# A transformer block whose eight experts are computed for all tokens: routed experts in their place

## The chip, the cores and the metric

One core of one Trainium2 chip runs the whole block as one program. The metric is the time of the program in device microseconds. The kernel before took 678.12 us (median of 3 runs, 676.47 to 679.12).

## The reference

The input x is 4 batches of 512 tokens with 128 features, fp32. Two layers follow. The first (a gated cross-attention layer with an MLP) is not touched. The second layer-norms x and runs causal attention (8 heads of 128, 2 key/value heads, group-quantised weights, keys and values). With its result h:

```python
hn = rms(h, g2).reshape(T, D)
probs = jax.nn.softmax(hn @ w_gate.T, axis=-1)
tv, ti = jax.lax.top_k(probs, TOPK)              # 2 of 8 experts
tv = tv / jnp.sum(tv, axis=-1, keepdims=True)
rw = jnp.zeros((T, E)).at[jnp.arange(T)[:, None], ti].set(tv)
for e in range(E):                                # 8 experts, FFN = 448
    up = silu(hn @ qgroup(w1[e]).T) * (hn @ qgroup(w3[e]).T)
    moe = moe + rw[:, e:e + 1] * (up @ qgroup(w2[e]).T)
return h + moe
```

For each token six of the eight terms of the sum are zero. 2048 tokens times 2 experts are 4096 pairs of token and expert.

## The kernel before

Five queues (SyncE as SP for the DMAs, TensorE as PE, VectorE as DVE, ScalarE as ACT, GpSimd as POOL) each run a list written out by hand, in order, and wait for each other by semaphores. Nothing reorders them. There are three stages.

Setup (0 to some 160 us of the trace). The first layer runs for all batches, and beside it the weights are quantised: DVE finds ranges (L880, L881), ACT or POOL scales and rounds (L1313, L1590), DVE clips (L899), PE transposes four 128x128 tiles at a time (`weights_T`, L434), ACT reads them out of PSUM (L1326). Expert weights stay whole numbers: w1 and w3 have one scale for each of 28 slots of 128 rows of FFN, applied later by ACT and DVE.

Attention (some 160 to 455 us). A loop over 32 heads g (batch b = g // 8, head hs = g % 8) with a lag of 2 between scores and values. What prepares the next batch and what finishes the last one is hung into fixed heads: `post_H` (output projection, L596), `mean_square` (L1100), `post_hn` (POOL, L1711 and following), `post_T4`, `post_logits`, `route` (DVE, top two of eight, L1126 to L1156), `post_rwT`. POOL sums the rotated queries (`q_sum`, L1692) and scales the probabilities (`probs`, L1698). In the last two turns PE transposes w2 (`w2_T`, L701) and ACT and DVE split it into high and low part (L1398, L1037). SP writes the 8x512 routing weights to DRAM and loads them back to all partitions (RWB).

Dense experts (455.5 us to the end). For each batch 28 steps j, each a slot of 128 FFN rows, with tokens along the columns:

```python
for k, w in ((0, W1T), (1, W3T)):                 # gate_up, L761 and L762
    pe.matmul(dst, w[:, j, :], hnT_hi[...], start=True, stop=False)
    pe.matmul(dst, w[:, j, :], hnT_lo[...], start=False, stop=True)
```

Every product with an fp32 activation is made of a high and a low part in fp32r. A step is: 4 matmuls of 512 columns (`gate_up`), silu on ACT (L1533), the product on DVE (`step_C`, L1271), its high part on ACT (L1540), its low part on POOL (`split_lo`, L1751), and 3 matmuls (`down`, L780 to L782), or 6 in the 4 steps that two experts share. So a batch has 28 x 4 + 32 x 3 = 208 matmuls of 512 columns. DVE weighs each expert's 128x512 result with RWB and adds it (`weigh`, L1251 to L1257), then PE transposes the sum, `final` (L1264) adds it to X and SP stores the batch. `up_hi` and `up_lo` have 4 buffers, `up` and `silu` 2. The first batch is written out with the last batch's `post_*` work between its steps, the other three are a hardware loop (`Fori`).

## Time and profile before

| | |
|---|---|
| three runs | 679.12, 678.12, 676.47 us |
| span of the profiled execution, first to last instruction | 677.5 us |
| PE busy | 571.1 us, 84% (3150 matmuls) |
| DVE busy | 523.0 us, 77% |
| POOL busy | 410.6 us, 61% |
| ACT busy | 406.6 us, 60% |
| granted PE clock, mean | 0.935 |
| DMA engines busy, hardware queue | 7.9% |

The trace is one execution. A busy PE is not a PE at its peak: matmuls overlap, so that the distance of two starts (the pitch) and not the duration of one is what it costs. The busy share is an average over three stages which have different limits.

### The profile page before, as it was taken

What the parts mean: (1) busy time and instruction counts of PE and PEld (TensorE: products, weight loads), DVE (VectorE), ACT (ScalarE), POOL (GpSimd) and SP (SyncE); (2) the same over time, 40 slices, a digit from 0 to 9 for tenths busy, and PEclk for the clock granted to TensorE, in tenths of its full rate; (3) what the DMA queues carried; (4) which work ended last, traced back from release to release, by engine and by line L of the source; (5) the groups of instructions that cost most, each with busy time, mean ns of one, the idle gap of its engine ahead of it and who ended that gap; (6) DMA issues with size and microseconds to landing.
All of it is one profiled execution on the core that took longest, in us unless ns stands there. A gap on an engine that the chain in (4) does not pass through costs nothing.

```text
span 677.5 us, 10625 instructions
## 1 busy us (share of the span) xinstructions
PE 571.1 (84%) x3150; PEld 447.0 (66%) x3150; DVE 523.0 (77%) x1344; ACT 406.6 (60%) x902; POOL 410.6 (61%) x591
## 2 busy tenths in 40 slices
PE   3686799545988998889898899888889999999996
PEld 2556749433765786668676686676667777777774
DVE  7989985989798979798889988862466566666564
ACT  2553573234676756665768656664467677677673
POOL 2206815544469746875488658524467777777775
PEclk9886899866999998999989899969799999999999
DMA  8100202000000000000000000030000300300300
GB/s 326 63 0 2 109 1 110 0 0 1 0 2 1 1 2 1 0 2 1 2 1 0 1 1 2 1 126 1 1 2 1 139 2 0 139 0 0 139 0 15
DMA packets 6065, 20.32 MB, mean 30 GB/s; under 512 B 353, under 2 KB 4706, under 8 KB 4738
## 3 DMA queue, kind: packets, MB, share of 16 engines
q1 hardware_dynamic: 6018, 19.75, 7.9%
q8 instruction: 22, 0.36, 0.2%
q14 instruction: 25, 0.20, 0.1%
HBM read 18.64 MB, written 1.11 MB: 29 GB/s over the span
## 4 chain that ended last, share of the span: by engine, by line
DVE 28%; PE 26%; POOL 22%; ACT 12%; issue 9%; DMA 1%; SPq 0%; POOLq 0%; ACTq 0%; DVEq 0%
POOL up_lo L1751 17%; PE bank L596 4%; PE bank L648 4%; ACT probsT_hi L1456 4%; ACT probs L1442 3%; DVE neg_max L1067 3%; PE bank L532 2%; PE bank L666 2%; PE bank L434 2%; DVE bn_parts L830 1%; PE bank L761 1%; PE bank L683 1%; PE bank L762 1%; DVE q_sin L1059 1%; DVE probsT_lo L1085 1%
## 5 line engine op out<-in xcount | busy, mean ns | idle before, releaser
L1751 POOL TENSOR_TENSOR up_lo<-up,up_hi 128x512 fp32r<-128x512 f32 x112 | 148.1, 1325 | 65.5 <-ACT up_hi L1540 65.4
L1271 DVE SCALAR_TENSOR_TENSOR up<-bank,q_scale,silu 128x512 f32<-128x512 f32 x112 | 83.7, 749 | 74.0 <-POOL up_lo L1751 60.4
L1533 ACT ACTIVATE silu<-bank,q_scale 128x512 f32<-128x512 f32 x112 | 76.9, 688 | 61.7 <-PE bank L762 61.6
L1698 POOL TENSOR_SCALAR probs<-probs,inv_sum 128x512 f32<-128x512 f32 (+3 forms) x128 | 65.7, 531 | 67.7 <-DVE inv_sum L1075 67.7
L648 PE MATMUL bank<-kT,q_rope 128*128 128x256 f32 (+3 forms) x256 | 97.1, 476 | 11.3 <-ACT probs L1442 9.6
L1442 ACT ACTIVATE probs<-bank,neg_max 128x256 f32<-128x256 f32 (+3 forms) x128 | 67.1, 534 | 42.5 <-DVE neg_max L1067 42.4
L1085 DVE SCALAR_TENSOR_TENSOR probsT_lo<-bank,kv_scale,probsT_hi 128x512 fp32r<-128x512 f32 (+3 forms) x128 | 65.6, 542 | 23.3 <-ACT probsT_hi L1456 23.3
L1540 ACT ACTIVATE up_hi<-up 128x512 fp32r<-128x512 f32 x112 | 69.9, 624 | 8.5 <-DVE up L1271 8.5
L1456 ACT ACTIVATE probsT_hi<-bank,kv_scale 128x512 fp32r<-128x512 f32 (+3 forms) x128 | 64.6, 535 | 13.3 <-PE bank L666 13.0
L648 PEld LDWEIGHTS bank<-kT,q_rope 128*128 128x128 f32 x256 | 40.8, 197 | 29.1 <-ACT probs L1442 14.5
L1067 DVE TENSOR_REDUCE neg_max<-bank 128x1 f32<-128x256 f32 (+3 forms) x128 | 56.2, 480 | 1.6 <-PE bank L651 1.5
L633 PE MATMUL bank<-xnT_hi,wqT_int 128*128 128x256 f32 x128 | 38.2, 319 | 19.0 <-DVE q_sin L1059 18.6
L780 PE MATMUL bank<-up_hi,w2T_hi 128*128 128x512 f32 (+1 forms) x128 | 48.7, 432 | 5.0 <-POOL up_lo L1751 4.9
L666 PE MATMUL bank<-consts,probs 128*128 128x128 f32 x320 | 46.4, 277 | 5.0 <-POOL probs L1698 5.0
L1692 POOL TENSOR_TENSOR q_rope<-q_cos,q_sin 128x512 f32<-128x512 f32 x32 | 40.9, 1279 | 14.7 <-DVE q_sin L1059 14.5
L1578 POOL TENSOR_TENSOR rstd<-var_eps,minus_half 128x4 f32<-128x4 f32 x20 | 20.6, 1030 | 45.9 <-DVE var_eps L837 45.9
L761 PE MATMUL bank<-hnT_hi,w1T_int 128*128 (+1 forms) x112 | 46.8, 418 | 1.8 <-ACT rwT L1479 0.7
L633 PEld LDWEIGHTS bank<-xnT_hi,wqT_int 128*128 128x128 f32 x128 | 25.1, 196 | 33.3 <-issue 32.9
L782 PE MATMUL bank<-up_hi,w2T_lo 128*128 128x512 f32 (+1 forms) x128 | 45.7, 397 | 0.0
L781 PE MATMUL bank<-up_lo,w2T_hi 128*128 128x512 f32 (+1 forms) x128 | 45.6, 397 | 0.0
L683 PE MATMUL bank<-probsT_hi,v_int 128*128 128x256 f32 (+2 forms) x128 | 44.5, 359 | 0.1
L762 PE MATMUL bank<-hnT_lo,w3T_int 128*128 (+1 forms) x112 | 44.4, 397 | 0.0
(229 smaller groups left out, 1490.3 us busy)
## 6 DMA issues: line engine op xcount, KB each, us to landing
rw_bcast<-routing SPq DMA_DIRECT2D x4, 2048.0 KB, 7.1
raw_odd<-in_raw SPq DMA_DIRECT2D x2, 1792.0 KB, 10.6
raw_even<-in_raw SPq DMA_DIRECT2D x1, 1792.0 KB, 7.3
raw_even<-in_raw SPq DMA_DIRECT2D x1, 1280.0 KB, 10.4
pack<-in_pack SPq DMA_DIRECT2D x1, 1152.0 KB
x_res<-in_x SPq DMA_DIRECT2D x4, 256.0 KB, 3.7
rope<-in_rope SPq DMA_DIRECT2D x1, 1024.0 KB, 14.8
out<-x_res SPq DMA_DIRECT2D x4, 256.0 KB, 2.8
```

Source lines behind the costliest of these rows:

```text
L633: pe.matmul(bank[5][:, k:k + 256], w, xnT_hi[:, b, c], start=True, stop=False)
L648: pe.matmul(bank[bk][:, at:at + w], tok(Qr[:, g % 2, :], qt), kT[:, b % 2, h // REP, 0:w], start=True, stop=False)
L666: ins = pe.transpose(bank[bk][:, at + (qt - kt) * P:at + (qt - kt + 1) * P], block_of(qt, kt), ident)
L1067: ins = dve.tensor_reduce(nmx[:, g % 4, qt:qt + 1], bank[bk][:, at:at + (qt + 1) * P], AX_X, ALU.max, negate=True)
L1085: ins = dve.scalar_tensor_tensor(PTl[:, c:c + w], bank[bk][:, at:at + w], kvscl[:, v:v + 1], PTh[:, c:c + w].bitcast(F32), ALU.mult, ALU.s ...
L1271: dve.scalar_tensor_tensor(up[:, j % 2, :], bank[2 * gu_slot(j) + 1][:, :], qscl[:, Q_W3 + j:Q_W3 + j + 1], sil[:, j % 2, :], ALU.mult, AL ...
L1442: ins = act.activation(EB[:, g % 3, E_AT[qt]:E_AT[qt] + w], bank[bk][:, at:at + w], ACT.Exp, bias=nmx[:, g % 4, qt:qt + 1], accum_out=esum ...
L1456: ins = act.activation(PTh[:, c:c + w], bank[bk][:, at:at + w], ACT.Copy, scale=kvscl[:, v:v + 1])
L1533: act.activation(sil[:, j % 2, :], bank[2 * gu_slot(j)][:, :], ACT.Silu, scale=qscl[:, Q_W1 + j:Q_W1 + j + 1]).then_inc(silu_s, 1)
L1540: act.activation(up_hi[:, j % 4, :], up[:, j % 2, :], ACT.Copy).then_inc(uphi_s, 1)
L1698: ins = pool.tensor_scalar(e, e, rinv[:, g % 4, qt:qt + 1], 1.0, ALU.mult, ALU.mult)
L1751: pool.tensor_tensor(up_lo[:, j % 4, :], up[:, j % 2, :], up_hi[:, j % 4, :].bitcast(F32), ALU.subtract).then_inc(uplo_s, 1)
```

## The change

All four batches' loops of dense experts go. In their place tokens are sorted by expert.

- A row for each pair of token and expert (130 floats: hn, an id, the routing weight) goes by an indirect DMA of POOL to `sorted_rows` in DRAM. `send(b)` issues 8 of them (128 rows each) for a batch: for batches 0 to 2 in head 7 of the next batch, for batch 3 after the loop. The row's place comes from `post_rank` (a prefix count by 5 or 6 small matmuls on PE) and `slots` (DVE). POOL's `post_hn` writes hn twice, once for each of the two rows.
- Each expert has its own region of 2048 rows. When the last batch is ranked, DVE makes a table (some 12 small operations) with the expert and the first row of each of 39 tiles of 128 rows. 39 is the most that 4096 pairs in 8 lists can fill; the loop always runs 39 times. All 17408 rows are filled with an "unused" id at the start (10 DMAs, 9.05 MB).
- SP loads a tile's rows (`value_load` of the table into a register, then a DMA of 65 KB; 16 buffers). PE, again with a register from the table, picks the expert's weights: 3 matmuls of 448 columns for the gate, 2 for the up product, tokens now on the partitions, then 4 transposes (`up_T`), then for 4 chunks one matmul of 256 and one of 128 columns (`down`). ACT makes silu and the high part, DVE the product (with the routing weight), the low part and the sum of the two halves of the result (`moe_row`). POOL stores the 128 result rows of each tile by one indirect DMA (`store_row`), each at its token.
- After all 39 tiles SP loads for each batch its two rows a token, DVE adds them to X, SP stores.
- To be addressed by a register weights carry their scales: POOL dequantises w1 (28 operations, `dequant(Q_W1, FT)`) before PE transposes it, and DVE keeps its low part; w3's scales go into w2 (`w2_scale` on DVE, then the high part on ACT, and the low part on POOL, `w2_lo`).
- The last batch's `post_H` to `slots` now come before the first tile and no longer between the steps of the first batch. hn is transposed in fp32 without a split; the routing weights' way through DRAM (`post_rwT`, RWB) goes.

```diff
+GROUPS = ((0, 1, 2, 3),)
+ROW = D + 2
+ROW_ID, ROW_W = D, D + 1
...
+        self.tiles = (slots + E_ * (P - 1)) // P
+        self.rows = E_ * self.tokens + (self.tiles - slots // P + 1) * P
...
+            for i in range(MT):
+                g = MG[GROUP_OF[i]]
+                if i == g.tile0:
+                    for b in g.batches:
+                        sp.wait_ge(sent_s[b], 16 * 2 * NT)
+                    sp.wait_ge(tbl_s, GROUP_OF[i] + 1)
+                if i == 0:
+                    sp.wait_ge(qcs_s, 2 * G)
+                    sp.wait_ge(qk_s, 3 * G)
+                if i >= HT_N:
+                    sp.wait_ge(sc_s[(i - HT_N) % Y_N], 16 * ((i - HT_N) // Y_N + 1))
+                row = sp.value_load(TBL[0:1, 1, i:i + 1], min_val=0, max_val=SORT_ROWS - P)
+                sp.dma_start(HT[:, i % HT_N, :], sorted_rows[bass.ds(row, P), :]).then_inc(ht_s[CHUNK_OF[i][0] % HT_SEMS], 16)
...
+            tokens = moe_rows.rearrange("(k b t p) d -> b p k t d", k=2, b=B, p=P)
+            for b in range(B):
+                last = MG[B_GROUP[b]].tile0 + MG[B_GROUP[b]].tiles
+                for n in range(Y_N):
+                    sp.wait_ge(sc_s[n], 16 * len(range(n, last, Y_N)))
+                if b >= 2:
+                    sp.wait_ge(fin_s, b - 1)
+                for k in range(2):
+                    sp.dma_start(YL[:, b % 2, k, :, :], tokens[b, :, k, :, :]).then_inc(yl_s[b % 2], 16)
+                if b:
+                    sp.wait_ge(fin_s, b)
+                    sp.dma_start(out[b - 1].rearrange("(t p) d -> p t d", p=P),
+                                 X[:, (b - 1) * NT:b * NT, :]).then_inc(out_s, 16)
+            sp.wait_ge(fin_s, B)
...
-                    if q in (Q_WKV, Q_WO, Q_WO + 4):
-                        pe.wait_ge(qdeq_s, 1)
+                    if Q_WKV <= q < Q_W3:
+                        pe.wait_ge(qdeq_s, 1 + (q >= Q_W1))
...
+                pe.matmul(bank[6][:, 0:w], LT[:, :], picked, start=True, stop=False)
+                for n in range(1, NT):
+                    pe.matmul(bank[6][:, n * E_:w], ONES[:, :], picked[:, 0:w - n * E_], start=False, stop=False)
+                ins = pe.matmul(bank[6][:, 0:w], ONES[:, :], SEEN[:, 0 if first else b, :].unsqueeze(1)
+                                .to_broadcast([P, NT, E_]), start=False, stop=True)
...
+            def tile_T(q):
+                first, n = CHUNKS[q]
+                pe.wait_ge(ht_s[q % HT_SEMS], 16 * sum(m for _, m in CHUNKS[q % HT_SEMS:q + 1:HT_SEMS]))
+                misc_free(hTlo_s, q + 1)
+                for i in range(first, first + n):
+                    ins = pe.transpose(bank[6][:, (i - first) * P:(i - first + 1) * P], HT[:, i % HT_N, 0:D], ident)
+                ins.then_inc(hTt_s, 1)
...
+            def gate_up(i):
+                q, j = CHUNK_OF[i]
+                pe.wait_ge(hTlo_s, q + 1)
+                if i >= 2:
+                    pe.wait_ge(silu_s, i - 1)
+                if i == MG[GROUP_OF[i]].tile0:
+                    pe.wait_ge(tbl_s, GROUP_OF[i] + 1)
+                e = pe.value_load(TBL[0:1, 0, i:i + 1], min_val=0, max_val=E_ - 1)
+                experts[i] = e
+                hi, lo = (a[:, q % 2, j * P:(j + 1) * P] for a in (hT_hi, hT_lo))
+                w1, w1l, w3 = (a[:, :, :].rearrange("p j c -> p (j c)")[:, bass.ds(e * FFN, FFN)]
+                               for a in (W1T, W1T_lo, W3T))
+                dst = bank[2 * (i % 2)][:, 0:FFN]
+                pe.matmul(dst, hi, w1, start=True, stop=False)
+                pe.matmul(dst, lo, w1, start=False, stop=False)
+                pe.matmul(dst, hi, w1l, start=False, stop=True).then_inc(gate_s, 1)
+                if i >= 2:
+                    pe.wait_ge(up_s, i - 1)
+                dst = bank[2 * (i % 2) + 1][:, 0:FFN]
+                pe.matmul(dst, hi, w3, start=True, stop=False)
+                pe.matmul(dst, lo, w3, start=False, stop=True).then_inc(upmm_s, 1)
...
+            def up_T(i):
+                pe.wait_ge(up_s, i + 1)
+                if i >= 3:
+                    pe.wait_ge(y_s, i - 2)
+                transpose_tiles(up_bank(i), lambda c: up[:, i % 2, c * P:(c + 1) * P]).then_inc(upT_s, 1)
+            def down(i):
+                pe.wait_ge(ulo_s, i + 1)
+                for c in range(EC):
+                    hi, lo = (a[:, i % 2, c * P:(c + 1) * P] for a in (uT_hi, uT_lo))
+                    w = experts[i] * (EC * 2 * D) + c * 2 * D
+                    both = lambda first, last: pe.matmul(up_bank(i)[:, 0:2 * D], hi, W2T[:, bass.ds(w, 2 * D)],
+                                                         start=first, stop=last)
+                    if c < EC - 1:
+                        both(c == 0, False)
+                    pe.matmul(up_bank(i)[:, 0:D], lo, W2T[:, bass.ds(w, D)], start=False, stop=False)
+                    if c == EC - 1:
+                        both(False, True).then_inc(y_mm, 1)
...
-            with pe.Fori(1, B) as b:
-                for j in range(FT):
-                    gate_up(b, j)
-                    if j < 3:
-                        down(b - 1, FT - 3 + j)
-                    else:
-                        down(b, j - 3)
-                    if j == 5:
-                        moe_T(b - 1)
-            for j in range(FT - 3, FT):
...
+            for n in range(MT + 2):
+                for q in range(1, len(CHUNKS)):
+                    if CHUNKS[q][0] == n + 2:
+                        tile_T(q)
+                if n < MT:
+                    gate_up(n)
+                if 0 <= n - 1 < MT:
+                    up_T(n - 1)
+                if n >= 2:
+                    down(n - 2)
...
-                for ins in w2_parts(k, upper, lambda rows, dst, src: dve.tensor_tensor(
-                        w2v(W2T_lo, rows, dst), src, w2v(W2T_hi, rows, dst).bitcast(F32), ALU.subtract)):
...
+            def w2_scale(n):
+                dve.wait_ge(w2t_s, n + 1)
+                if n >= 2:
+                    dve.wait_ge(w2lo_s, n - 1)
+                dve.tensor_tensor(w2tmp[:, n % 2, :, :].rearrange("p c (m a) -> p c a m", a=2),
+                                  w2_bank(n)[:, :].rearrange("p (c a m) -> p c a m", a=2, m=64),
+                                  S3[:, n, :].unsqueeze(2).unsqueeze(3).to_broadcast([P, EC, 2, 64]),
+                                  ALU.mult).then_inc(w2s_s, 1)
...
+                dve.tensor_tensor(ZR[:, b % 2, :, :, ROW_W], Lg[:, 6, :, 0:2],
+                                  Lg[:, 9, :, 0:1].to_broadcast([P, NT, 2]), ALU.mult)
+                dve.tensor_copy(ZR[:, b % 2, :, :, ROW_ID].bitcast(I32), IDS[:, b, :, :])
...
+                own.step(dve.tensor_tensor(RANK[:, :].rearrange("p (t e) -> p t e", e=E_),
+                                           bank[6][:, 0:w].rearrange("p (t e) -> p t e", e=E_),
+                                           ECAP[:, n, :].unsqueeze(1).to_broadcast([P, NT, E_]), ALU.add))
+                own.wait()
+                own.step(dve.tensor_tensor(RANK2[:, :, :, :].rearrange("p k t e -> p k (t e)"),
+                                           Lg[:, 11:13, :, :].rearrange("p k t e -> p k (t e)"),
+                                           RANK[:, :].unsqueeze(1).to_broadcast([P, 2, w]), ALU.mult))
+                own.wait()
+                with nc.allow_low_precision("one of the eight terms is not zero, and it is a whole number"):
+                    dve.tensor_reduce(SLOT[:, b % 2, :, :], RANK2[:, :, :, :], AX_X, ALU.add).then_inc(slot_s, 1)
...
+            def up_rows(i):
+                dve.wait_ge(silu_s, i + 1)
+                dve.wait_ge(upmm_s, i + 1)
+                if i >= 2:
+                    dve.wait_ge(upT_s, i - 1)
+                dve.scalar_tensor_tensor(up[:, i % 2, 0:FFN], bank[2 * (i % 2) + 1][:, 0:FFN],
+                                         HT[:, i % HT_N, ROW_W:ROW_W + 1], sil[:, i % 2, :],
+                                         ALU.mult, ALU.mult).then_inc(up_s, 1)
+            def upT_lo(i):
+                dve.wait_ge(uhi_s, i + 1)
+                dve.tensor_tensor(uT_lo[:, i % 2, :], up_bank(i)[:, :], uT_hi[:, i % 2, :].bitcast(F32),
+                                  ALU.subtract).then_inc(ulo_s, 1)
+            def moe_row(i):
+                dve.wait_ge(y_mm, i + 1)
+                if i >= Y_N:
+                    dve.wait_ge(sc_s[i % Y_N], 16 * (i // Y_N))
+                dve.tensor_reduce(Y[:, i % Y_N, :], up_bank(i)[:, 0:2 * D].rearrange("p (a d) -> p d a", a=2),
+                                  AX_X, ALU.add).then_inc(y_s, 1)
...
+            for b in range(B):
+                dve.wait_ge(yl_s[b % 2], 32 * (b // 2 + 1))
                 dve.wait_ge(hx_s, b + 1)
-                xb = X[:, bass.ds(b * NT, NT), :]
-                dve.scalar_tensor_tensor(xb, tiles(bank[7]), tgate[:, 1:2], xb, ALU.mult, ALU.add)\
+                own.step(dve.tensor_tensor(YL[:, b % 2, 0, :, :], YL[:, b % 2, 0, :, :], YL[:, b % 2, 1, :, :],
+                                           ALU.add))
+                own.wait()
+                xb = X[:, b * NT:(b + 1) * NT, :]
+                dve.scalar_tensor_tensor(xb, YL[:, b % 2, 0, :, :], tgate[:, 1:2], xb, ALU.mult, ALU.add)\
                    .then_inc(fin_s, 1)
...
+            def silu(i):
+                act.wait_ge(gate_s, i + 1)
+                if i >= 2:
+                    act.wait_ge(up_s, i - 1)
+                act.activation(sil[:, i % 2, :], bank[2 * (i % 2)][:, 0:FFN], ACT.Silu).then_inc(silu_s, 1)
+            def upT_hi(i):
+                act.wait_ge(upT_s, i + 1)
+                if i >= 2:
+                    act.wait_ge(y_mm, i - 1)
+                act.activation(uT_hi[:, i % 2, :], up_bank(i)[:, :], ACT.Copy).then_inc(uhi_s, 1)
...
+            dequant(Q_W1, FT, qdeq_s)
...
+                for k in range(2):
+                    for t in range(NT):
+                        n = b * NT + t
+                        ins = pool.tensor_scalar(ZR[:, b % 2, t, k, 0:D], Hres[:, n, :], rms_t[:, 1, n:n + 1], 1.0,
+                                                 ALU.mult, ALU.mult)
...
+            def send(b):
+                pool.wait_ge(slot_s, b + 1)
+                pool.wait_ge(hn2_s, b + 1)
+                if b == 0:
+                    pool.wait_ge(filled_s, 16 * FILLS)
...
+                        pool.indirect_dma_start(
+                            sorted_rows, bass.IndirectOffsetOnAxis(SLOT[:, b % 2, k, t:t + 1], 0),
+                            ZR[:, b % 2, t, k, :], None).then_inc(sent_s[b], 16)
...
+            def w2_lo(n):
+                pool.wait_ge(w2hi_s, n + 1)
+                pool.tensor_tensor(w2_part(n, 1), w2tmp[:, n % 2, :, :], w2_part(n, 0).bitcast(F32), ALU.subtract)\
+                    .then_inc(w2lo_s, 1)
...
-            def split_lo(b, j):
-                pool.wait_ge(uphi_s, b * FT + (j + 1))
-                pool.tensor_tensor(up_lo[:, j % 4, :], up[:, j % 2, :],
-                                   up_hi[:, j % 4, :].bitcast(F32), ALU.subtract).then_inc(uplo_s, 1)
...
+            def store_row(i):
+                pool.wait_ge(y_s, i + 1)
+                pool.indirect_dma_start(
+                    moe_rows, bass.IndirectOffsetOnAxis(HT[:, i % HT_N, ROW_ID:ROW_ID + 1].bitcast(U32), 0),
+                    Y[:, i % Y_N, :], None, bounds_check=2 * B * S - 1, oob_is_err=False)\
+                    .then_inc(sc_s[i % Y_N], 16)
+            post_hn(B - 1)
+            send(B - 1)
+            for i in range(MT):
+                store_row(i)
```

## Rows read from the trace of the kernel before

**Rows 1.** The page, part 4: the chain that ended last, by engine.

```profile
DVE 28%; PE 26%; POOL 22%; ACT 12%; issue 9%; DMA 1%; SPq 0%; POOLq 0%; ACTq 0%; DVEq 0%
```

**Rows 2.** Busy time by stage: us, busy (instructions) per engine, clock, DMA share, GB/s.

```profile
440.00:460.00 20.00, 16.98 (x121) 15.01 (x122) 11.66 (x30) 13.58 (x34) 4.15 (x10) 0.74 0.29 107
...
515.00:569.00 54.00, 54.00 (x239) 42.02 (x238) 34.91 (x50) 38.29 (x64) 41.75 (x33) 1.00 0.12 45
```

**Rows 3.** The chain in order of time (start, us, what), starts of two passes.

```profile
573.31 2.09 issue
...
621.34 2.13 issue
```

**Rows 4.** Tile up_lo: min/median/max ns, first and last start, forms.

```profile
L1751 POOL TENSOR_TENSOR up_lo<-up,up_hi x112: 1261/1292/1754, 460.4 to 669.1; 128x512 fp32r<-128x512 f32 x112
```

**Rows 5.** Groups of instructions 480 to 660 us: busy us, mean ns, idle before.

```profile
L1271 DVE SCALAR_TENSOR_TENSOR up<-bank,q_scale,silu 128x512 f32<-128x512 f32 x101 | 75.6, 749 | 59.7 <-POOL up_lo L1751 50.9 <-ACT silu L1533 8.8
L1533 ACT ACTIVATE silu<-bank,q_scale 128x512 f32<-128x512 f32 x101 | 69.5, 688 | 51.8 <-PE bank L762 51.7
...
L1255 DVE TENSOR_TENSOR weighted<-bank,rw_bcast 128x512 f32<-128x512 f32 x25 | 17.0, 681 | 0.0
```

**Rows 6.** Timeline (start us, us, engine, line, op) of PE, attention stage.

```profile
303.35 0.28 PE L683 MATMUL bank<-probsT_hi,v_int 128*128 128x256 f32 x1
303.46 0.28 PE L684 MATMUL bank<-probsT_lo,v_int 128*128 128x256 f32 x1
...
304.33 1.04 PE L666 MATMUL bank<-consts,probs 128*128 128x128 f32 x8
```

**Rows 7.** Timeline, DVE's reduction of one PSUM bank.

```profile
42.58 0.69 DVE L955 TENSOR_REDUCE xmx<-bank 128x16 f32<-128x512 f32 x1 [1.67 <-PE bank L483]
```

**Rows 8.** Timeline of the first microseconds, SP's DMA issues.

```profile
1.19 2.07 SPq L396 DMA_DIRECT2D x_res<-in_x  x4
...
6.00 1.23 SPq L403 DMA_DIRECT2D mask<-in_mask  x1
```

**Rows 9.** DMA issues: line, engine, count, KB each, median us to landing.

```profile
out<-x_res SPq DMA_DIRECT2D x4, 256.0 KB, 2.8
consts<-in_cst SPq DMA_DIRECT2D x1, 86.0 KB, 2.0
```

**Rows 10.** The page, part 5: POOL's power over 128x4.

```profile
L1578 POOL TENSOR_TENSOR rstd<-var_eps,minus_half 128x4 f32<-128x4 f32 x20 | 20.6, 1030 | 45.9 <-DVE var_eps L837 45.9
```

**Rows 11.** Timeline of the setup.

```profile
80.72 9.51 DVE L899 TENSOR_SCALAR raw_odd<-raw_odd,q_tmp,q_hi 128x128 f32<-128x128 f32 x28
...
99.45 9.74 POOL L1590 TENSOR_SCALAR raw_even<-raw_even,q_inv 128x128 f32<-128x128 f32 x28 [16.23 <-DVE q_tmp L874]
...
109.83 0.89 DVE L830 BATCH_NORM_STATS2 bn_parts<-bank 128x6 f32<-128x128 f32 x4 [10.48 <-PE bank L546]
```

**Rows 12.** Timeline of POOL around head 7 of batch 1.

```profile
298.13 0.41 POOL L1685 TENSOR_SCALAR v_int<-kv_y 128x256 fp32r<-128x256 f32 x1
300.98 2.06 POOL L1698 TENSOR_SCALAR probs<-probs,inv_sum 128x512 f32<-128x512 f32 x4 [2.45 <-DVE inv_sum L1075]
```

**Rows 13.** Timeline, from the last heads to the first dense steps.

```profile
444.76 1.73 POOL L1643 TENSOR_SCALAR h_res<-x_res,rstd,rms_tmp 128x128 f32<-128x128 f32 x4
...
455.70 0.60 ACT L1465 ACTIVATE oT<-bank 128x512 f32<-128x512 f32 x1 [1.83 <-PE bank L684]
...
462.99 3.81 PE L596 MATMUL bank<-woT,oT 128*128 128x128 f32 x32 [0.87 <-DVE h_res L1094]
...
470.10 1.41 POOL L1711 TENSOR_SCALAR z_norm<-h_res,rms_tmp 128x128 f32<-128x128 f32 x4
```

**Rows 14.** Timeline, the last batch's logits and routing.

```profile
476.44 0.59 PE L612 MATMUL bank<-consts,hnT_hi 128*128 128x8 f32 x2 [0.55 <-DVE hnT_lo L1110]
...
487.42 0.18 DVE L1126 TENSOR_REDUCE router<-router 128x4 f32<-128x32 f32 x1
...
490.92 0.19 DVE L1156 TENSOR_TENSOR router<-router 128x32 f32<-128x32 f32 x1
```

565 lines of the change are left out of this document (290 added, 275 removed).

## Prediction

> **What bounds the kernel now.** I read the page's chain first: no engine owns it [rows 1]. The busy time by stage then splits it. In the dense stage from 515 us on PE is busy all the time at the full clock, 54.00 us for 239 matmuls (0.226 us each), while DVE, ACT and POOL are busy 35 to 42 us [rows 2]. The chain shows where a pass of the hardware loop begins: 573.31 and 621.34, so a batch takes 48.03 us, and 208 matmuls in it are 0.231 us each [rows 3]. The chain names POOL's up_lo there, but it only keeps pace: 28 of its 1.29 us [rows 4] are 36 us. So the dense stage is bound by PE's columns, and that is what the change cuts: 4 x 208 x 512 = 426,000 columns now; afterwards 39 tiles x (5 x 448 + 5 x 128 + 4 x 384) = 172,000. Against this, a chain that is now spread through the first batch will stand bare before the first tile, and DMAs enter it.
>
> The interval that is replaced starts with ACT's last read of a head's output, 455.70 + 0.60 = 456.3 us [rows 13], and ends at 677.5: 221.2 us.
>
> **One tile in steady state.** Matmuls of 256 columns are 0.12 us apart, eight transposes take 1.04 us of which the last alone is some 0.27, so 0.11 each [rows 6]. Between 0.12 for 256 and 0.231 for 512, 448 columns are 0.20. PE: 5 x 0.20 = 1.02; 5 transposes 0.55; down 4 x 0.12 and four of 128 columns. These have no row. Lower bound: 0.11, the pitch of a transpose, which loads as many weights. Upper bound: 0.23, an fp32 product of 128 columns (32 records in 3.81 us, two a product [rows 13]). I take the lower one for the sum, 0.44, since the loads of weights are equal. Sum 2.5 us, at most 3.0. DVE: the product 0.749 x 448/512, some 0.68, the low part 0.68, a quarter of a 512-column read for the tile 0.19 [rows 5], the reduction of 256 columns, 0.69 for 512 [rows 7] so some 0.42: 1.97. ACT: silu 0.62, high part 0.62, 0.17: 1.4. PE is the bound on paper. But each tile is a chain through four engines, up_T(i) waits for moe_row(i-2), every fourth turn puts another 0.7 us on ACT and DVE, and PE reads a register. The upper end is PE's 3.0 and the whole of such a turn's 0.7 unhidden, 3.7; the lower is 2.5. No row is nearer to one end, so I take the middle, 3.05 us, rounded down. 39 x 3.05 = 119 us (98 to 144).
>
> **DMAs.** No POOL DMA is in this trace. Issue on SP: 2.07 us for 4, and 1.23 for the mask's 128 short rows [rows 8]. POOL's own cheapest operation whose time is not in its elements is the power of 128x4, 1.03 us [rows 10]. So an indirect DMA of 128 rows holds POOL between 0.5 us and 2.5 us (two of the 1.29 [rows 4]); I take 1.1, nearest to the power. Landing 2.0 us for 86 KB, 2.8 for 256 KB [rows 9]; I take 2.0. A value_load on SP has no row either; with its DMA I take 0.95 (0.5 to 1.5).
>
> **Setup, +1.2 us** (-1 to +5). POOL's 28 dequantisations, 9.7 us by the same operation at 99.45, fit between DVE's clip (ends 90.2) and that row, before which POOL idles 16.23 us: POOL is free at 100.0, PE needs w1 at 100.5. The seven low parts (7 x 0.68 = 4.8) fall where DVE idles 10.48 us before 109.83 [rows 11]. If DVE were late there, all seven would count. About nine small constants after DVE's first quantisation stand on its path: 1.2. The fills are behind all loads and need some 30 us of DMA time; raw w3 is asked for only at 76 us.
>
> **Attention, +6 us** (-2 to +30). DVE, PE and ACT stay about even per batch (a split and three small operations go, seven come). POOL gets 1.4 us of copies and three times 8 indirect DMAs. Head 7 of batch 1 leaves it idle 2.45 us between 298.54 and 300.98 [rows 12]; behind the sends stand the values of the next batch and `probs`, for which PE waits two turns later, some 4 us of slack. 8.8 - 2.45 - 4 is some 2 us a send.
>
> **w2 and the bare chain.** w2_scale(n) waits for w2_lo(n-2) on POOL, which gets there only after `hidden`, 444.76 + 1.73 [rows 13]. Eight rounds at some 1.45 us, of which the last `probsT_hi`, scores and `read_o` are behind four: the last read of o moves from 456.3 to some 460.1, **+3.8** (0 to 8). From there, each step from the row that it has now (those without a row here are from the same timeline): post_H 7.6 for 64 records (3.81 for 32) plus 0.9 for a clock that was 0.74 before [rows 2, 13], 8.5; add 0.9; mean square 1.4; power 1.5; hn 1.4 [rows 13]; transposes 1.0 and copy 0.8; logits 1.8, half of what twice as many products take from 476.44 on; maximum, exp 1.0; routing 3.6, as 487.42 to 491.11 [rows 14]; rank 0.8; slots 1.1. **23.8** (19 to 30). Eight sends 8.8 and landing 2.0: **10.8** (6 to 22); the table (some 3 us of DVE) is hidden behind them. Four tile loads, 3.8 of issue and 2.0 of landing, transposes, high and low part 2.5: **8.3**. Then the 39 tiles, **119**. After the last gate: silu, product, transposes, high, low, down, row, 4.5; the last store 3.1: **7.6**. Then the return: two loads, 1.0 of issue and 3.2 of landing, two DVE operations 1.5; batches 2 and 3 load only once the buffers are free, 3.5 to 4 us each; out 0.4 + 2.8: **16.5** (12 to 20).
>
> **Sum.** 3.8 + 23.8 + 10.8 + 8.3 + 119 + 7.6 + 16.5 = 189.8, in place of 221.2: 31.4 less. With +1.2 and +6 it is 24.2 us less than the span: 653.3. The median of the runs is 0.6 above the span: **654 us**.
>
> **Rivals.**
> 1. The indirect DMA is dear. 32 of them stand on the path (8 bare, 24 in POOL's full attention stage); 24.2/32 = 0.76, so from 1.86 us each the kernel is slower than before. At 2.1: 654 + 32 = 686. For it: POOL's time for one and the same shape goes from 1261 to 1754 ns [rows 4], so something slows it. Against: POOL idles in the bare chain, and nothing else uses it in the loop. The Trainium skill, SBUF — State Buffer, "Who interferes with whom", speaks against the change here: DVE's two-port operations keep GpSimd from writing the descriptors of its own DMAs. By that rule the sends in attention, where DVE is busy nearly all the time, would be the dear ones, and this rival the likelier; the spread of up_lo is in line with it. 0.14.
> 2. The loop is bound by waits: PE's register load is in its in-order queue and is not hidden, and the chain adds to it. Priced by the other end, 3.7 us a tile: 654 + 39 x 0.65 = 679, no change; the loss begins at 3.67. For it: at the start of a pass PE's chain has 2.09 us of "issue" [rows 3]. Against: PE may run ahead over 1 us of `down`. The Trainium skill, DMA: Bandwidth & Descriptors, "Latency and other measured facts", puts the floor of a register load at some 600 ns: 39 x 0.6 would be an estimated 23 us, about this rival. 0.16.
> 3. PE's count holds: 2.6 us a tile, and the sends cost attention nothing. 654 - 17.6 - 6 = 630. For it: in the dense stage PE reaches its count to a per cent [rows 2]. 0.20.
> That the change does not do what it says can hardly be: the loop has 39 turns whatever the tokens.
> My forecast, 640 to 668: 0.50.
>
> **Numbers.** Likeliest 654; its own range 640 to 668. The 8 in 10 range goes from 622 (below rival 3) to 690 (rival 1 with a little more). About 0.5% (3.4 us) is what can be told from no change. Faster: 0.50 + 0.20 and a little of rival 2, 0.72. Same: 0.07, out of rival 2. Slower: 0.14 and the rest of rival 2, 0.21.
>
> **What would show it.** Starts of silu 3.05 us apart with PE nearly always busy at the full clock confirm the tile; if they are 3.5 or more, the wait before PE's first gate matmul tells rival 2, and a lower granted clock would go with it. The gap between the last attention matmul and the first of the tiles should be some 44 us, of which the sends are 11. Heads 0 of batches 2 and 3, after a send, should be 2 us later. PE's transposes of w1 should still start at some 100 us. A last tile 20 us before the end shows the return. Wrong I am above all if an indirect DMA is not near 1.1 us, or if the 128-column matmuls cost 0.23: that alone is 39 x 0.48 = 19 us.

## The result and the profile after

The changed kernel takes **661.31 us** (median of four runs, 661.0 to 662.3) beside 678.49 us of the kernel before on the same chip: a ratio of 0.9745, 95% interval 0.9724 to 0.9767. That is 2.55% faster. Its profiled execution has a span of 659.2 us, at a mean granted clock of 0.861 where it was 0.935. Forecast were 654 us, with 640 to 668 as the likeliest case's own range.

The page of the changed kernel: busy time by engine, the granted clock in 40 slices, and the chain of work by engine, which answers to [rows 1].

```profile
PE 483.4 (73%) x2979; PEld 400.0 (61%) x2979; DVE 484.5 (73%) x1335; ACT 316.5 (48%) x755; POOL 358.4 (54%) x605
...
PEclk9886989965998999888899977989758559999995
...
PE 38%; DVE 30%; POOL 14%; issue 8%; ACT 6%; DMA 3%; SPq 1%; POOLq 0%; DVEq 0%; ACTq 0%
...
L1895 POOL DMA_INDIRECT sorted_rows<-z_norm_hn_rows,slot x32 | 31.6, 988 | 25.1 <-issue 15.2
```

The change saves work, and PE's share of the span falls from 84% to 73%. The clock dips for some five slices (7 5 8 5 5) at 461 to 544 us, at the end of attention and before the tiles; from 511 to 527 us PE is busy only 0.43 us. And POOL's indirect DMAs, which did not exist before, are 31.6 us of busy time and stand on the chain.

Now the stretch of the tiles and the one between (busy time by stage; the columns are those of [rows 2], with ACT's and POOL's as the fourth and fifth pair):

```profile
500.00:560.00 60.00, 26.76 (x167) 24.25 (x166) 22.25 (x75) 12.48 (x21) 18.78 (x25) 0.69 0.13 35
560.00:620.00 60.00, 60.00 (x436) 57.15 (x435) 45.44 (x80) 31.06 (x55) 23.70 (x25) 1.00 0.16 47
```

From 560 us on PE is busy all the time at the full clock, as in the dense stage of [rows 2]: the loop of tiles is as PE-bound as what it replaced. The starts of silu run from 541.19 to 634.55, 38 steps of 2.457 us. One ordinary tile on PE (timeline: start, us, engine, line, operation):

```profile
572.04 0.36 PE L865 MATMUL bank<-w1T_hi,tile_hnT_hi 128*128 x1
572.25 0.36 PE L866 MATMUL bank<-w1T_hi,tile_hnT_lo 128*128 x1
...
572.85 0.37 PE L872 MATMUL bank<-w3T_int,tile_hnT_lo 128*128 x1
573.05 0.60 PE L505 MATMUL bank<-consts,up 128*128 128x128 f32 x4
573.41 0.36 PE L885 MATMUL bank<-w2T_hi_lo,upT_hi 128*128 x1
573.61 0.22 PE L889 MATMUL bank<-w2T_hi_lo,upT_lo 128*128 x1
573.67 0.34 PE L885 MATMUL bank<-w2T_hi_lo,upT_hi 128*128 x1
573.84 0.22 PE L889 MATMUL bank<-w2T_hi_lo,upT_lo 128*128 x1
...
574.41 0.60 PE L847 MATMUL bank<-consts,tile_rows 128*128 128x128 f32 x4
574.77 0.45 PE L865 MATMUL bank<-w1T_hi,tile_hnT_hi 128*128 x1
```

Five products of 448 columns take 1.01 us (572.04 to 573.05), four transposes 0.36, the eight products of down 1.00 (a pair of 256 and 128 columns 0.23), together 2.37; four transposes for the next chunk, 0.36 every fourth tile, make 2.46. There is no gap for the register load.

Attention is where the time goes that the forecast did not expect. From here on, head n is the stretch from one start of DVE's reciprocal `inv_sum` to the next, counted from 0 (batch 1's rows are post-processed in the heads of batch 2, and so on). Heads 13 to 15, busy time by stage, of the kernel before:

```profile
283.60:291.20 7.60, 7.19 (x41) 5.27 (x41) 7.41 (x17) 4.86 (x14) 6.38 (x12) 1.00 0.00 0
291.20:300.72 9.52, 7.76 (x49) 5.66 (x47) 9.25 (x41) 5.59 (x15) 7.07 (x14) 1.00 0.01 3
300.72:308.05 7.33, 6.52 (x44) 5.35 (x42) 7.07 (x17) 4.68 (x14) 4.61 (x8) 1.00 0.00 1
```

and of the changed kernel:

```profile
283.10:294.19 11.09, 7.36 (x40) 5.57 (x40) 10.62 (x42) 4.86 (x14) 7.67 (x14) 0.90 0.00 1
294.19:306.40 12.21, 9.49 (x51) 7.38 (x50) 7.14 (x20) 4.79 (x14) 9.00 (x11) 0.68 0.09 29
306.40:320.05 13.65, 7.97 (x40) 6.53 (x40) 7.38 (x17) 5.58 (x16) 9.31 (x17) 0.87 0.04 15
```

24.45 us have become 36.95. Three things can be seen. Routing (DVE's 41 or 42 instructions) is now in head 13, not in head 14, and makes it 11.09 us. Head 14 takes 12.21 us with no engine busy in it for more than 9.5, at a granted clock of 0.68 (1 is the full 2.4 GHz, 0.5 half of it). Head 15 holds the rest of the sends. They stand so on POOL (timeline; in brackets the idle time before and what ended it):

```profile
299.20 1.24 POOL L1895 DMA_INDIRECT sorted_rows<-z_norm_hn_rows,slot  x1 [1.42 <-DVE slot L1287]
300.74 0.96 POOL L1895 DMA_INDIRECT sorted_rows<-z_norm_hn_rows,slot  x1 [0.30 <-issue]
...
307.06 0.96 POOL L1895 DMA_INDIRECT sorted_rows<-z_norm_hn_rows,slot  x1 [0.30 <-issue]
310.02 0.96 POOL L1895 DMA_INDIRECT sorted_rows<-z_norm_hn_rows,slot  x1 [2.00 <-issue]
...
313.70 2.06 POOL L1860 TENSOR_SCALAR probs<-probs,inv_sum 128x512 f32<-128x512 f32 x4
```

One every 1.27 us, and the eighth 1.7 us later than that: a block holds POOL 11.8 us, from 299.20 to 310.98. `probs` of the next head, four rows of value operations behind it, starts only at 313.70, and PE's longest wait in these heads is for it:

```profile
315.81 1.97 PE L754 MATMUL bank<-consts,probs 128*128 128x128 f32 x8 [5.16 <-POOL probs L1860]
```

### The profile page after: what moved, and what is told of

Read it like the earlier page. It is cut to its first block, busy times and chain, and to the rows that moved or that the text cites. A ratio compares the mean times of both kernels' runs of the same rounds, so it can differ in the third digit from the quotient of the medians.

```text
span 659.2 us, 10234 instructions
## 1 busy us (share of the span) xinstructions
PE 483.4 (73%) x2979; PEld 400.0 (61%) x2979; DVE 484.5 (73%) x1335; ACT 316.5 (48%) x755; POOL 358.4 (54%) x605
## 4 chain that ended last, share of the span: by engine, by line
PE 38%; DVE 30%; POOL 14%; issue 8%; ACT 6%; DMA 3%; SPq 1%; POOLq 0%; DVEq 0%; ACTq 0%
PE bank L736 5%; POOL sorted_rows L1895 5%; PE bank L505 4%; PE bank L885 3%; PE bank L671 3%; DVE neg_max L1173 3%; PE bank L754 3%; PE bank L603 2%; DVE bn_parts L920 2%; ACT probsT_hi L1614 2%; DVE probsT_lo L1191 2%; POOL probs L1860 2%; ACT probs L1600 2%; PE bank L889 2%; DVE z_norm_hn_rows L936 1%
## 5 line engine op out<-in xcount | busy, mean ns | idle before, releaser
L1940 POOL DMA_INDIRECT moe_out<-moe_rows,tile_rows x39 | 38.4, 984 | 75.0 <-DVE moe_rows L1421 74.1
L754 PE MATMUL bank<-consts,probs 128*128 128x128 f32 x320 | 50.4, 294 | 24.0 <-POOL probs L1860 24.0
L754 PEld LDWEIGHTS bank<-consts,probs 128*128 128x128 f32 x320 | 38.5, 151 | 29.7 <-POOL probs L1860 25.7
L1854 POOL TENSOR_TENSOR q_rope<-q_cos,q_sin 128x512 f32<-128x512 f32 x32 | 40.9, 1277 | 14.5 <-DVE q_sin L1165 14.4
L1737 POOL TENSOR_TENSOR rstd<-var_eps,minus_half 128x4 f32<-128x4 f32 x20 | 20.5, 1027 | 45.6 <-DVE var_eps L927 45.6
L885 PE MATMUL bank<-w2T_hi_lo,upT_hi 128*128 x156 | 45.1, 341 | 0.3 <-DVE upT_lo L1414 0.2
L1895 POOL DMA_INDIRECT sorted_rows<-z_norm_hn_rows,slot x32 | 31.6, 988 | 25.1 <-issue 15.2
L772 PE MATMUL bank<-probsT_lo,v_int 128*128 128x256 f32 (+2 forms) x128 | 41.4, 343 | 0.0
L1408 DVE SCALAR_TENSOR_TENSOR up<-bank,tile_rows,silu 128x448 f32<-128x448 f32 x39 | 26.6, 682 | 17.6 <-ACT silu L1694 13.0
L1163 DVE SCALAR_TENSOR_TENSOR q_cos<-bank,q_scale,rope 128x256 f32<-128x256 f32 x64 | 30.4, 475 | 10.9 <-PE bank L722 10.6
L1694 ACT ACTIVATE silu<-bank 128x448 f32<-128x448 f32 x39 | 21.2, 544 | 29.5 <-PE bank L867 29.5
L722 PE MATMUL bank<-xnT_lo,wqT_int 128*128 128x256 f32 x128 | 35.2, 295 | 0.0
```

The costliest lines, as they stand in the source:

```text
L754: ins = pe.transpose(bank[bk][:, at + (qt - kt) * P:at + (qt - kt + 1) * P], block_of(qt, kt), ident)
L772: ins = pe.matmul(dst, w, PTl[:, c], start=False, stop=(kt == NT - 1))
L885: both = lambda first, last: pe.matmul(up_bank(i)[:, 0:2 * D], hi, W2T[:, bass.ds(w, 2 * D)], start=first, stop=last)
L1895: pool.indirect_dma_start(sorted_rows, bass.IndirectOffsetOnAxis(SLOT[:, b % 2, k, t:t + 1], 0), ZR[:, b % 2, t, k, :], None).then_inc(sen ...
```

## The experiments

All changes are against the changed kernel unless they name another. Three lengths from each trace go with the medians: heads 13 to 15, heads 8 to 30 (start of head 8 to start of head 31), and from there to the start of ACT's last read of a head's output. They leave out what lies ahead of head 8, which differs by up to 2.6 us between these traces (it starts at 234.24 us in e2 and at 236.86 in e1). Each length is that of one trace.

| kernel | heads 13–15 | heads 8–30 | head 31 to last read | median us |
|---|---|---|---|---|
| before | 24.45 | 207.6 | 13.8 | 678 |
| after | 36.95 | 232.3 | 25.0 | 661.3 |
| e1, no early sends | 31.1 | 219.9 | 16.9 | 639.6 |
| e2, sends spread | 31.0 | 224.1 | 16.9 | 646.1 |
| e3, scratch 2048 | 35.3 | 231.8 | 23.5 | 657.5 |
| e8, e2 + ranks later | 28.1 | 218.3 | 16.9 | 638.1 |
| e9, e8 + routing in head 7 | 24.7 | 212.9 | 18.1 | 635.3 |
| e12, e9 without early sends | 24.7 | 206.1 | 16.9 | 628.6 |
| e6, e9 + scratch + buffers | 24.7 | 211.9 | 18.1 | 629.7 |

**e1: no sends in attention.**

```diff
-                if 1 <= b <= B - 1 and hs == H - 1:
-                    send(b - 1)
```

(and the waits for those sends; the return reads the last batch's rows four times.)

> Leaves out the 24 indirect DMAs that send the rows of batches 0 to 2 (so only the last batch's rows reach the sorted list; the return reads the last batch's rows for every batch); the loop still has its 39 tiles. The copies of hn, the ranks, slots and all else of the change stay. Theory A (the sends, issued as blocks of eight, hold POOL for 11.7 us each and what is queued behind them, values, probs and q_sum, holds attention): DVE's lateness of 25 to 33 us at the end of attention goes, so 661.3 - 31 = about 630 us (626 to 635), and the head that starts 12.0 us late after the first send starts within 2 us of the kernel before. Theory B (the rest of what each batch got: seven small DVE operations, the rank products, the second copies): only the issue itself goes, under 10 us, so 652 us or more, and head 16 is still over 6 us late.

Measured: 639.55 us, ratio to before 0.9435 [0.9402, 0.9467]. 21.8 us less, where theory A said 31 and B under 10. Neither holds alone. The last two lengths of the table show where the 24 sends cost: two blocks 12.4 us between heads 8 and 31, the third, which has the low parts of w2 behind it, 8.1; together 20.5. But heads 8 to 30 still take 12.3 us more than before. What is left in heads 13 to 15 is this, in e1's timeline, first of PE, then of DVE:

```profile
295.07 0.55 PE L722 MATMUL bank<-xnT_hi,wqT_int 128*128 128x256 f32 x1 [3.32 <-DVE q_sin L1166]
...
298.24 0.19 PE L707 MATMUL bank<-seen,ones 128*128 128x32 bf16 x1
301.21 1.09 PE L506 MATMUL bank<-consts,kv_y 128*128 128x128 f32 x4 [2.78 <-DVE slot L1286]
```

```profile
300.85 0.22 DVE L1286 TENSOR_REDUCE slot<-rank_picked 128x8 uint32<-128x64 f32 x1
304.98 0.48 DVE L1164 SCALAR_TENSOR_TENSOR q_cos<-bank,q_scale,rope 128x256 f32<-128x256 f32 x1 [3.91 <-PE bank L723]
```

PE puts the rank products into bank 6 (L707) and wants the same bank for the key transposes right behind (L506). It waits until DVE, which has two row maxima, the products of the next q and 1.3 us of w2's range to do first, has computed the slots. Then DVE waits 3.91 us for PE. Both wait in turn, and the first row shows a second wait, 3.32 us behind routing. The clock adds to it. In the changed kernel's trace the eight products behind these key transposes take 2.43 us (299.77 to 302.20, granted clock 0.52), and the same eight of the next head 1.37 (308.62 to 309.99, clock 1.00).

**e2: the same sends, one per head.**

```diff
-                if 1 <= b <= B - 1 and hs == H - 1:
-                    send(b - 1)
+                if 1 <= b <= B - 1 and hs == H - 1:
+                    send(b - 1, 0, 1)
+                if 2 <= b <= B - 1 and hs < H - 1:
+                    send(b - 2, hs + 1, 1)
...
+            send(B - 2, 1, 2 * NT - 1)
```

> All 32 sends stay, but those of batches 0 and 1 are issued one per head (the first in head 7, where the block stood, the others in the seven heads behind it); of batch 2 the first stands in head 7 and seven behind POOL's last low parts of w2, where it idles. Theory A (it is the block that hurts, as attention has slack on POOL in every head that 1.3 us fit into): almost all of e1's gain comes back, 631 to 638 us. Theory B (POOL's total time counts: each of the 24 costs its 1.27 us wherever it stands, less the three long waits of the eighth): 655 to 661 us.

Measured: 646.06 us, 0.9519 [0.9492, 0.9545]: 15.3 us less than the block order, and 6.5 more than with no sends. Theory A's 631 to 638 missed, since it put all of attention's loss on the sends; but of the 21.8 us that they cost as blocks, spreading gives back 15.3. The part behind head 31 is as short as without sends (16.9 us): the seven moved behind the low parts of w2 are nearly free there (POOL comes 0.5 us late to the work behind them).

**e3: more descriptor scratch.**

```diff
-    nc = _bacc.Bacc(..., dynamic_dma_scratch_size=1024)
+    nc = _bacc.Bacc(..., dynamic_dma_scratch_size=2048)
```

> The only edit: the descriptor scratch of POOL's DMAs is 2048 bytes a partition in place of 1024. Theory C (the eighth send in a row waits 1.9 us in place of 0.3 because the ring has room for seven DMAs of 128 rows, and must wait for the first to be done): the eighth issues 0.3 us behind the seventh, four times 1.6 us = 6 us less: 655 us. Theory D (the wait is of something else, a count of DMAs in flight or the first's landing): 661 us and the same 1.9 us before the eighth.

Measured: 657.53 us, 0.9696 [0.9669, 0.9724]; 3.8 us less, not 6. The last two sends of the last block, timeline of POOL, first in the changed kernel:

```profile
524.45 0.96 POOL L1895 DMA_INDIRECT sorted_rows<-z_norm_hn_rows,slot  x1 [0.30 <-issue]
527.32 0.96 POOL L1895 DMA_INDIRECT sorted_rows<-z_norm_hn_rows,slot  x1 [1.91 <-issue]
```

then with 2048:

```profile
521.57 0.96 POOL L1895 DMA_INDIRECT sorted_rows<-z_norm_hn_rows,slot  x1 [0.30 <-issue]
522.83 0.96 POOL L1895 DMA_INDIRECT sorted_rows<-z_norm_hn_rows,slot  x1 [0.30 <-issue]
```

The long wait of the eighth is gone in all four blocks, so it was room in the scratch, as theory C has it. But the first send of a row is not what the eighth waits for: in the changed kernel the first landed at 302.84 us, the seventh at 309.43, and the eighth starts 0.6 us behind that, as in every other case (526.74 and 527.32 in the last block). Nor is it always the eighth of a row. In e2 the seventh of a row of seven waits:

```profile
483.31 0.96 POOL L1894 DMA_INDIRECT sorted_rows<-z_norm_hn_rows,slot  x1 [0.30 <-issue]
486.30 0.98 POOL L1894 DMA_INDIRECT sorted_rows<-z_norm_hn_rows,slot  x1 [2.03 <-issue]
```

It is the 24th send of the program; with 1024 the 8th, 16th, 24th and 32nd are the ones that can wait, each until the send ahead of it has landed, and e2's 8th and 16th, alone in their heads, do not. What it is in the scratch that turns over every eighth send was not tested.

In each of the last two blocks the wait's removal is worth 1.6 us; there POOL is the path. In the first two it shortens heads 15 and 23 by 1.8 us each, but heads 16, 19 and 24 are 1.2, 1.0 and 0.9 us longer, and heads 8 to 30 gain only 0.5. Head 16, busy by stage, in the changed kernel:

```profile
320.05:328.48 8.43, 8.43 (x51) 6.48 (x49) 8.04 (x22) 5.61 (x16) 5.47 (x11) 1.00 0.00 1
```

with 2048:

```profile
317.74:327.34 9.60, 9.60 (x52) 6.95 (x51) 8.24 (x22) 5.72 (x16) 5.52 (x11) 0.92 0.00 1
```

PE is busy all the time in both, and the clock is 0.92 in place of 1.00 (0.83 and 0.93 in heads 19 and 24). So a gain ahead of a head can be lost in it to a lower clock; why the clock fell there was not tested.

**e7 and e10: the register load, doubled and left out.**

```diff
                 e = pe.value_load(TBL[0:1, 0, i:i + 1], ...)
-                experts[i] = e
+                experts[i] = pe.value_load(TBL[0:1, 0, i:i + 1], ...)
```

> PE loads the expert's number into a register a second time in each tile, ahead of its gate and up products. Theory E (the load is hidden behind the products already queued): the starts of silu stay 2.455 us apart and the time within 2 us of 661.3. Theory F (my second rival: a register load stands bare in PE's queue, and the 2.455 us hold one): each tile grows by that load's price, 0.3 to 0.6 us, so 673 to 685 us.

Measured: 669.09 us, 0.9868 [0.9842, 0.9895]; starts of silu 2.614 us apart. Neither theory: a second load costs 0.157 us a tile, 6.1 us over the 39 of the 7.8 us by which the time grew, where E said nothing and F 0.3 or more. That left open whether the first one costs the same:

```diff
-                e = pe.value_load(TBL[0:1, 0, i:i + 1], ...)
+                e = i % E_
```

> Leaves out PE's register load: tile i takes expert i mod 8, a constant. With e7 this measures the disputed wait of my second rival. If the one load a tile is hidden (a tile is at PE's own count, and only the second load of e7 showed in part), the starts of silu stay 2.45 us apart and the time is 661 (within 1.5 us). If a load costs what e7's second one did, 0.16 us, they are 2.30 us apart and the time is 655.

Measured: 660.87 us, 0.9746 [0.9716, 0.9776]; starts of silu 2.462 us apart, as with the load (2.457). One load a tile is hidden behind the products that PE has queued; only a second one shows. Where PE has nothing queued it does show: from the last slots to the first silu e10 takes 24.13 us, the changed kernel 25.10 and e7 25.86, so the very first load costs 1.0 us, once. It is part of the 2.58 us of "issue" ahead of PE's first gate product, which are 1.61 in e10.

**e8: the ranks behind the other products.** e2 with PE's order in head 7 changed:

```diff
-                    {4: post_T4, 5: post_logits, 7: post_rank}.get(...)(b - 1)
+                    {4: post_T4, 5: post_logits}.get(...)(b - 1)
...
                     pv(g - LAG)
+                if 1 <= b < B and hs == H - 1:
+                    post_rank(b - 1)
```

> e2 (the spread sends, 646.1 us) with one more edit: in head 7 PE issues the rank products behind the products of probabilities and values instead of ahead of the transposes of the next batch's keys. What e1 and e2 left open is why attention still ends some 14 us late without any block of sends. Theory G (a handoff over bank 6: PE's key transposes wait 2.8 us a batch until DVE, late in its own head, has read the ranks; DVE then waits 3.9 us for the products behind them, and PE's clock falls to 0.68): most of the 6 us that batches 1 and 2 each lose there goes, so 634 to 639 us and a head 14 that takes 8 to 9 us in place of 12.2. Theory H (it is the amount of new DVE work and its place in head 6): under 3 us, 643 us or more.

Measured: 638.08 us, 0.9399 [0.9350, 0.9448]: 8.0 us less than e2 by the medians and 5.8 less in heads 8 to 30 of the traces, as theory G has it, with no work removed. Waits of PE and of DVE from 285 to 325 us (for what: us in all, times, longest), first of e2, PE then DVE:

```profile
PE bank L721 <- DVE q_sin L1165: 3.6, 2, 3.3
PE bank L505 <- DVE slot L1287: 2.7, 1, 2.7
...
DVE q_cos L1163 <- PE bank L722: 3.9, 1, 3.9
```

and of e8:

```profile
PE bank L721 <- DVE q_sin L1167: 3.6, 2, 3.3
PE bank L505 <- DVE xnT_lo L1123: 0.5, 1, 0.5
...
DVE rank L1280 <- PE bank L706: 1.0, 1, 1.0
```

PE's wait for the slots is gone, and DVE's 3.9 us too; it waits 1.0 us for the ranks instead. (PE's 5.2 us for `probs` came of the block of sends and are gone in e2 already.) Head 14 takes 9.24 us in place of 12.1, a little over the 8 to 9 of theory G. The wait for `q_sin`, behind routing, stays.

**e9: routing back in head 7.** Ranks and slots follow in head 0 of the next batch, the sends in the eight heads behind.

```diff
-                    {5: post_logits, 7: slots}.get(...)(b - 1)
-                if 1 <= b < B and hs == 6:
-                    route(b - 1)
+                    {5: post_logits, 7: route}.get(...)(b - 1)
...
+                if 2 <= b <= B and hs == 0:
+                    slots(b - 2)
```

> As e8, and routing goes back to head 7, where the kernel before has it; rank products and slots follow in head 0 of the next batch, and the sends are spread over the eight heads behind that (those of batch 2 all behind POOL's last low parts of w2). If the move of routing from head 7 to head 6, beside the clips of the keys, costs anything of its own (PE waits 3.3 us for DVE's q_sin there, 1.3 us in the kernel before), this is 2 to 6 us faster than e8: 630 to 635 us, and head 31 starts within 5 us of the kernel before. If the place does not matter, it equals e8 within 1.5 us.

Measured: 635.25 us, 0.9360 [0.9328, 0.9393], 2.8 us less than e8 (the intervals overlap). In the traces heads 8 to 30 are 5.4 us shorter, heads 13 to 15 are within 0.3 us of the kernel before, the granted clock of head 14 is 1.00, after 0.68 in e1 and 0.75 in e8, and PE waits 1.3 us for `q_sin` in place of 3.3. The edit moves routing and the ranks at once, so the share of each in this gain is not shown. Some is given back behind head 31: the last send of batch 1 stands there (18.1 us beside 16.9), and the eight of batch 2 hold POOL behind the last read, so that its next work, the last batch's `post_hn`, comes 1.0 us late:

```profile
478.22 0.96 POOL L1896 DMA_INDIRECT sorted_rows<-z_norm_hn_rows,slot  x1 [1.91 <-issue]
479.25 0.20 POOL L1869 TENSOR_SCALAR rms_tmp<-rms_tmp 128x4 f32<-128x4 f32 x1
```

Head 31 starts 6.1 us later than before, not within 5.

**e12: e9 without its early sends.**

> e9 (635.3 us) without its 24 sends of batches 0 to 2 (so only the last batch's rows reach the sorted list; the return reads the last batch's rows for every batch). It closes the account of attention: e1 took the sends out where they stood as blocks, this takes them out where they are spread. If spread sends are free, as POOL idles somewhere in nearly every head, the time is within 1 us of e9, 634 to 636. If each still costs its 1.3 us in the heads in which POOL is busy over 90% (in e9's trace head 20, of 10.19 us with 9.64 busy, and head 27, of 12.03 us with 11.04), two or three of them a batch, it is 3 to 6 us faster: 629 to 632.

Measured: 628.60 us, 0.9261 [0.9237, 0.9285]: 6.7 us less than e9. So spread sends are not free: 24 of 1.27 us are 30 us of POOL's time, and 6.7 get through. (In the traces it is 6.7 us in heads 8 to 30, 1.3 from there to the last read and 1.0 behind it; e12's is 1.3 us later at head 8, so the medians may show too little.) Heads 20 and 27 of e9 (busy by stage; POOL's is the last pair before the clock):

```profile
346.83:357.02 10.19, 7.67 (x42) 5.79 (x42) 6.91 (x18) 6.18 (x19) 9.64 (x18) 0.88 0.02 7
412.01:424.04 12.03, 7.78 (x41) 6.16 (x41) 6.95 (x18) 6.58 (x19) 11.04 (x20) 0.86 0.03 11
```

and of e12:

```profile
347.19:356.81 9.62, 7.72 (x47) 5.76 (x46) 6.63 (x17) 6.04 (x19) 9.30 (x18) 1.00 0.01 2
...
409.66:420.30 10.64, 7.65 (x38) 5.95 (x38) 6.72 (x18) 6.57 (x19) 8.93 (x18) 0.84 0.00 0
```

In these heads POOL is over 90% busy with its sends, and they grow by 0.6 and 1.4 us. Heads 19, 21 and 29 grow by 1.2, 1.0 and 1.5 us, at granted clocks of 0.86, 0.94 and 0.79 where e12 has 1.00; what of that is POOL's time and what the clock's was not measured apart. With no early send, the ranks late and routing in head 7, heads 8 to 30 take 206.1 us beside 207.6 before: on balance nothing else of the change costs attention anything. Head by head it does: head 27 is 1.8 us longer than before, heads 10 and 18 are 1.1 shorter.

**e5: a buffer for each load of the return.** Batches 2 and 3 use the space of the rotary tables, and the stores of `out` now stand behind all the loads.

```diff
+        YL2 = ROPE[:, :, :].rearrange("p (s k) (t d) -> p s k t d", s=2, t=NT)
...
-                if b >= 2:
-                    sp.wait_ge(fin_s, b - 1)
```

> The eight loads of the return all have a buffer of their own (two batches' in the space of the rotary tables, dead by then), so none waits until DVE has freed one. If the 16.3 us of the return are a chain of load, sum and next load, the last sum starts 5 us earlier: about 656 us. If the loads share the queues' rate so that the eighth lands no earlier (2 MB), under 2 us: 660.

Measured: 659.77 us, 0.9729 [0.9701, 0.9757], 1.5 us less by the medians, with overlapping intervals; the span is 2.2 less. That is near the second expectation (under 2 us) and not the first (5). The last sum of two rows, DVE's timeline, in the changed kernel:

```profile
655.00 0.69 DVE L1450 TENSOR_TENSOR moe_tokens<-moe_tokens 128x512 f32<-128x512 f32 x1 [1.25 <-DMA moe_tokens<-moe_out]
```

in e5:

```profile
646.72 0.69 DVE L1447 TENSOR_TENSOR moe_tokens<-moe_tokens 128x512 f32<-128x512 f32 x1 [6.87 <-DMA moe_tokens<-moe_out]
649.03 0.69 DVE L1447 TENSOR_TENSOR moe_tokens<-moe_tokens 128x512 f32<-128x512 f32 x1 [0.83 <-DMA moe_tokens<-moe_out]
...
652.82 0.69 DVE L1447 TENSOR_TENSOR rope<-rope 128x512 f32<-128x512 f32 x1 [0.55 <-DMA rope<-moe_out]
```

DVE still waits for a DMA before each sum, though all are under way: the loads land some 2 us apart, two of 256 KB each. So 2.2 us of the return went on waiting for a free buffer; the time of the transfers themselves stays.

**e6: what helped, together.** e9's order, the scratch of 2048 and e5's buffers.

> A kernel that computes everything, with the edits that helped: e9's order (635.3 us), the descriptor scratch of 2048 bytes (e3) and a buffer for each load of the return (e5). Of e3's four waits of 1.6 us only those of a block of eight that lies on the path are left, that of the last batch: -1.6. e5 gave 1.5 to 2.2: together 631 to 632 us, a ratio of 0.93 to the kernel before. If the two lie on the same slack it stays at 633 or more.

Measured: **629.66 us**, 0.9278 [0.9254, 0.9302]. It computes all that the changed kernel does and is 31.7 us below it, at 7.2% less than the kernel before, 5.6 less than e9 where 3.3 to 4.3 were expected. Part of the surplus is the eighth wait of batch 2's block, which the expectation left out: from the last read to the first of the last eight sends it is 24.1 us, 24.9 in e9.

## Why the prediction came out near, and which steps failed

By the span: forecast 653.3 us, measured 659.2. Term by term, forecast, then measured:

- **Setup, +1.2: +0.6.** Head 8 starts at 234.85 where it was 234.26, which is less than such starts differ between traces (2.6 us). Right as far as that shows: the transposes of w1 start at 100.52, and POOL's dequantisation ends at 100.30, as [rows 11] promised.
- **Attention, +6: 32.8.** 24.7 between the starts of heads 8 and 31, and 8.1 for the third block. This step failed, by 26.8 us, in two places.
  - "DVE, PE and ACT stay about even per batch" counted operations and not their order. e1 shows 12.3 us with no early send at all, e8 and e9 take it away by order alone. The diff that I read moved routing one head earlier and put the rank products ahead of a user of the same bank; that handoff had to be followed instruction by instruction, as the sends were.
  - The hold of a send was 8.8 us and is 11.8: 1.27 us in place of 1.1 a DMA, and 1.6 to 1.8 for the eighth's wait. The cover, 2.45 of idle time [rows 12] and 4 of slack, was 6.45 and came out as 5.0 (11.8 less the 6.8 that a block costs, 20.5 / 3). Price less cover was forecast as a small difference of two large terms, and so 2.4 us became 6.8.
- **w2 phase, +3.8: +3.1** (16.90 us in e1 from head 31 to the last read, 13.82 before). Right, with the mechanism named.
- **Bare chain, 23.8: 23.6** (492.75 to 516.31). Right in sum. The output projection took 9.24 us where 8.5 were forecast, at a granted clock of 0.79 (1.00 in its row [rows 13]), and ranks and slots 1.1 where 1.9 were.
- **Last sends and landing, 10.8: 14.4** (516.31 to 530.75, SP's first tile load). The DMA was 1.27 in place of 1.1, and the eighth waited (e3 gets its 1.6 us back).
- **Loads to the first gate, 8.3: 8.9** (to 539.67).
- **The loop, 119: 95.8** (39 x 2.457). The second step that failed. PE's count, 2.5 us, was right to 0.05: 1.01 for the 448 columns where [rows 6] gave 1.02, and for the 128 columns nearly the lower end of the two (down takes 1.00 where 0.92 were forecast, the transposes 0.45 where 0.55 were). What failed is the choice of "the middle, 3.05 us": the 0.55 us of waits does not exist. e10 shows that the register load is hidden. No chain through the other engines holds PE either, which is busy 60.00 of 60.00 us.
- **Drain and return, 7.6 and 16.5: 7.4 and 16.3.**

The two failures are +26.8 and -23.2 us. With +3.6 and +0.6 beside them, and less 0.6, 0.7, 0.2, 0.2 and 0.2, they make 5.9 us, the whole difference. The total came out near because they cancel, and that is luck: nothing ties one to the other. Had the loop been taken at PE's count, 39 x 2.5 = 97.5, the forecast would have been 632.5 us and the measured time 29 us above it.

The rivals. Rival 3 (PE's count holds, sends free: 630) had its first half right and its second wrong. Rival 2 (waits in the loop) fell: one load of a register costs nothing here, and a second 0.16 us. The Trainium skill, DMA: Bandwidth & Descriptors, "Latency and other measured facts", puts a register load's floor at some 600 ns; in the loop no run shows a price of that size, as one is wholly overlapped and the second is mostly so; with nothing queued ahead of it the first one cost 1.0 us (e10).

Rival 1 (a dear indirect DMA) had the right place, POOL in attention, and the wrong price: 0.96 us of POOL each, 1.27 with what lies between. Its break-even of 1.86 us counted all 32 at their full length; of a block's 11.8 us in attention 6.8 got through. A busy DVE did not make the sends dear: from 299.20 to 310.98, with DVE busy 6.80 of 11.78 us, they take 0.96 us with 0.30 between, and from 518.00 to 528.20, with DVE busy 1.39 of 10.20, the same. The Trainium skill, SBUF — State Buffer, "Who interferes with whom", names copy, cast and `tensor_scalar` as the operations of DVE that can go into a two-port mode, and in the first stretch DVE runs none of them, so that stretch does not test the rule; the prediction took it for one of any busy DVE. One send of the changed kernel does stand beside DVE's clips, which are `tensor_scalar` (L989), and it is hardly dearer:

```profile
395.28 1.02 POOL L1895 DMA_INDIRECT sorted_rows<-z_norm_hn_rows,slot  x1 [2.06 <-issue]
```

Of e2's sends that stand alone the five beside clips take 1.10 to 1.15 us, and the others behind the first one 1.06 to 1.11.

Of what was to be looked for: silu 3.05 us apart (2.457), heads 0 of batches 2 and 3 later by 2 us each (12.0, and 21.9 with those 12.0 in it), w1's transposes at some 100 us (100.52), the gap of some 44 us before the tiles with 11 of sends (from ACT's last read, 492.75, to 539.67 it is 46.9, with 14.4).
